# A vision block on one core: two row maxima and one weight split in another order

**Profile.** One profiled execution on the slowest core, in us unless ns is written; L12 is line 12 of the kernel. 1 busy time (PEld: TensorE's weight loads), 2 busy tenths in 40 slices (PEclk: granted clock), 3 DMA queues, 4 the chain that ended last, 5 costly groups with the idle time before them and its releaser, 6 DMA issues.

```text
span 233.9 us, 5028 instructions
## 1 busy us (share of the span) xinstructions
PE 208.5 (89%) x2074; PEld 196.1 (84%) x2074; DVE 161.5 (69%) x268; ACT 97.3 (42%) x177; POOL 75.5 (32%) x78
## 2 busy tenths in 40 slices
PE   0155969999996999999999999999999999999994
PEld 0034759999785679999999999999989999999994
DVE  1788897762886777712246726737998979998872
ACT  3687859956774135673411715326320031000000
POOL 1151799000575243141273865706900000000000
PEclk9999999999999999999999999999999999999999
DMA  6999000000000002014049960400220210000003
GB/s 196 264 317 387 12 3 1 0 3 0 3 6 3 3 1 91 3 69 137 5 150 235 223 246 0 182 0 1 92 90 3 90 59 35 0 0 3 0 0 104
DMA packets 5598, 17.64 MB, mean 75 GB/s; under 512 B 997, under 2 KB 1832, under 8 KB 5320
## 3 DMA queue, kind: packets, MB, share of 16 engines
q1 hardware_dynamic: 5576, 17.32, 23.9%
HBM read 16.66 MB, written 0.67 MB: 74 GB/s over the span
## 4 chain that ended last, share of the span: by engine, by line
PE 76%; DVE 14%; issue 4%; DMA 3%; ACT 1%; SPq 1%; POOL 0%; DVEq 0%
PE ps L257 20%; PE ps L259 19%; PE ps L258 19%; PE ps L1236 4%; PE ps L1395 4%; DMA tw<-tok_weight 3%; PE ps L1443 2%; DVE rden L935 2%; PE ps L1279 2%; DVE stat L812 2%; PE ps L1254 1%; PE ps L1266 1%; PE ps L1423 1%; PE ps L1293 1%; DVE vT L1035 1%
## 5 line engine op out<-in xcount | busy, mean ns | idle before, releaser
L1071 DVE TENSOR_TENSOR gx<-maskb,oT 128x1184 fp32r<-128x1184 uint8 x32 | 45.3, 1442 | 5.1 <-PE ps L259 5.1
L1035 DVE COPY_PREDICATED vT<-maskb,ps 128x592 f32<-128x592 uint8 x28 | 23.3, 832 | 26.1 <-PE ps L259 26.1
L257 PE MATMUL ps<-x2hi,velo 128*128 128x296 f32 x128 | 39.6, 309 | 0.4 <-DVE vT L1035 0.4
L257 PE MATMUL ps<-gx,oelo 128*128 128x296 f32 x128 | 38.5, 300 | 0.0
L259 PE MATMUL ps<-gx,oehi 128*128 128x296 f32 x128 | 38.3, 299 | 0.0
L259 PE MATMUL ps<-x2hi,vehi 128*128 128x296 f32 x128 | 38.2, 298 | 0.0
L258 PE MATMUL ps<-gx,oehi 128*128 128x296 f32 x128 | 38.1, 298 | 0.0
L258 PE MATMUL ps<-x2lo,vehi 128*128 128x296 f32 x128 | 38.0, 297 | 0.0
L257 PEld LDWEIGHTS ps<-x2hi,velo 128*128 128x128 f32 x128 | 24.1, 188 | 0.7 <-DVE vT L1035 0.6
L258 PEld LDWEIGHTS ps<-x2lo,vehi 128*128 128x128 f32 x128 | 24.2, 189 | 0.0
L258 PEld LDWEIGHTS ps<-gx,oehi 128*128 128x128 f32 x128 | 24.1, 189 | 0.0
(11 more groups left out here) (149 smaller groups left out, 490.8 us busy)
## 6 DMA issues: line engine op xcount, KB each, us to landing
veraw<-value_w SPq DMA_DIRECT2D x8, 512.0 KB, 4.4
oeraw<-output_w SPq DMA_DIRECT2D x8, 512.0 KB, 3.8
maskb<-mask_rows SPq DMA_DIRECT2D x8, 296.0 KB, 7.4
xp<-x_rows SPq DMA_DIRECT2D x6, 336.0 KB, 9.2
wqraw<-w_qkv SPq DMA_DIRECT2D x1, 1280.0 KB, 13.4
w2raw<-w_qkgate SPq DMA_DIRECT2D x1, 1088.0 KB, 15.6
tw<-tok_weight SPq DMA_DIRECT2D x1, 768.0 KB, 7.8
out<-yo SPq DMA_DIRECT2D x4, 148.0 KB, 1.9
```

The source lines that it names most:

```text
L257: pe.matmul(o, llo, rhi, start=start, stop=False)
L1035: dve.copy_predicated(by_half(vT[:, c, 0:T]), by_half(maskb[:, c * NE + e]), ps[:, VB[n % 2]:VB[n % 2] + 2, 0:HALF]).then_inc(sm["sel_read ...
L1071: dve.tensor_tensor(gx[:, k % NGR].rearrange("p a b t -> p a (b t)"), bcast(maskb[:, k], 1, 2), oT[:, c].bitcast(F32), ALU.mult).then_inc( ...
```

**Starting point.**

- median of three runs: 238.08 us (235.97 to 238.49)
- the profiled execution, its own time: 235.97 us
- its span in the profile: 233.9 us
- busy: TensorE, its weight loads: 89%, 84%
- busy: VectorE, ScalarE, GpSimd: 69%, 42%, 32%
- chain that ended last: TensorE, VectorE, issue, DMA, ScalarE: 76%, 14%, 4%, 3%, 1%
- granted TensorE clock: 1.0 throughout

**Reference program.**

```
# x: 16 images, 36 patches each of 768 numbers (+ class token = 37 rows); D = 256
xn = patches * rsqrt(mean(patches**2) + 1e-6)                  # per row
xq = clip(round(xn * 127/absmax(xn)), -128, 127) * absmax(xn)/127
wq = clip(round(w / mean|w|), -1, 1) * mean|w|                 # ternary weight
h  = concat([cls, xq @ wq.T]) + pos
h  = h + attention(layernorm(h))        # 16 heads; rotated scores over unrotated denominators
n2 = layernorm(h)
values = gate * (n2 @ value_experts[chosen])                   # 8 heads, 1 of 8 experts per row and head
h  = h + sum_heads(gate * (softmax(causal(q k.T)) @ values) @ output_experts[chosen])
```

**Change tried.** In VectorE's program `absmax(2)` goes from ahead of the wait for the weight's total to behind the clipping of the weight, and `absmax(4)` from ahead of `quantised(2)` to behind it and the small weight scale. In the table `OE_LO_AT` the fourth unit goes from step 26 to step 25, which on GpSimd sets it ahead of `probabilities(3)`.

```diff
         OE_HI_AT = [8, 12, 22, 24, 26]
-        OE_LO_AT = [9, 13, 23, 26]
+        OE_LO_AT = [9, 13, 23, 25]
...
             quantised(1)
-            absmax(2)
             dve.wait_ge(sm["tot_ps"], 1)
             step("wscale", dve.tensor_scalar(small[:, 1:2], ps[:, 6, 0:1], 1.0 / (D * DIN), Q_EPS, ALU.mult, ALU.max))
             step("wscale", dve.reciprocal(small[:, 2:3], small[:, 1:2]))
             step("clip_t", dve.tensor_scalar(tw[:], tw[:], small[:, 2:3], 1.0, ALU.mult, ALU.min))
             dve.tensor_scalar(tw[:], tw[:], -1.0, ROUND, ALU.max, ALU.add).then_inc(sm["tern_pre"], 1)
+            absmax(2)
             quant_scales([2])
             absmax(3)
             quant_scales([3])
-            absmax(4)
             quantised(2)
             step("wscale", dve.tensor_scalar(small[:, 3:4], small[:, 1:2], 1.0 / 127.0, None, ALU.mult))
+            absmax(4)
             absmax(5)
             quant_scales([4, 5])
```

**Forecast.** VectorE was taken to set the pace until about 34 us, then almost only TensorE. The terms 0.0 + 0.5 + 0.0 gave +0.5 us (0.2%), so 238.5 us, between 236.0 and 239.8; within 1% had chance 0.90.

**Outcome.** The changed kernel is slower by 0.76%, about 1.8 us. The ratio leaves out the slow executions, at a lower granted clock, which the two medians include.

A forecast was written before the change was run, and what follows sets the result against it.

The forecast's parts named there:

- The weight path is ahead of the moved maximum and stays; moving it out of the gap starts nothing earlier: VectorE's quantising stage: absmax(2) ran in a gap with 0.32 us idle before the weight's total; moving it gains nothing.
- The rival, that the maximum of group 2 holds the weight path up in other executions: Third block of x lands over 1 us later; the move gives 1 to 2.5 us back; faster by over 1%: 0.05.
- The moved maximum costs VectorE 0.87 us: absmax(2) behind the weight clipping on VectorE: its 0.94 us less 0.07 us overlap with the instruction ahead.
- The later scale of group 2 costs ScalarE nothing: Quantising stage: scale ready near 17.1 us instead of 16.2, but ScalarE takes it only at 17.18, after the ternary copy.
- The waiting ahead of the quantising of group 3 absorbs part; 0.5 us stay: quantised(3) on VectorE moves from 21.60, after 0.26 us of waiting, to near 22.1 us; about 0.5 us reaches the end.
- The last probabilities come 2.4 us later, 0.5 us ahead of their transpose; that costs nothing, or a few tenths: Late on GpSimd: probabilities delayed behind output unit 3's low half, still before TensorE's transpose at 169.96 us; summed as 0.0.
- The split and the probabilities are both in hand, so they end together near 169.4 us in either order: Late on GpSimd: swapping output unit 3's low half and the last probabilities leaves the pair's end near 169.4 us.

**Why the prediction had the direction right and the size too small.**

The prediction forecast +0.5 us and a time of 238.5 us between 236.0 and 239.8. Measured were +0.76%, about 1.8 us, and 239.19 us. The forecast rise of 0.2% lies outside the interval of the measured one, 0.53% to 0.97%. The main cause is the one that it priced at nothing: with GpSimd's order changed alone the kernel was 0.58% slower [0.23%, 0.93%], about 1.4 us by the times, and the trace was 0.95 us longer from TensorE's arrival at the last transpose of probabilities to the end. The two row maxima alone gave 0.22% [-0.11%, 0.55%], and 0.70 us in the trace of their stage. The two add up to the whole within the noise; as their intervals overlap, that the first is the larger part rests on the traces too.

- **The weight path is ahead of the moved maximum and stays; moving it out of the gap starts nothing earlier: right.** VectorE idled 1.17 us for the weight's total instead of 0.32, and the first clipping began 0.39 us behind the first use of the total in both kernels. The rival, that the maximum of group 2 holds the weight path up in other executions, would have made the kernel faster; the times show none of it.
- **The moved maximum costs VectorE 0.87 us: the size was off.** It cost 1.04 us, and 1.06 us when it was moved without the maximum of group 4 (9.31 us for 8.25 from the first use of the total to the quantising of group 3, and a kernel 0.53% slower [0.15%, 0.92%]). Where it was, its result had been ready for long; now the scale stands right behind it and starts 0.10 us after the reduce ends (16.91 against 16.81), where independent instructions overlap by 0.07 to 0.09 us.
- **The later scale of group 2 costs ScalarE nothing: off by 0.18 us.** ScalarE took it 4.01 us behind the first use of the total (17.55 - 13.54) for 3.83 before (17.18 - 13.35), now after the scale and not after the ternary copy. VectorE came to the quantising of group 2 without idling, so this was not what held it up.
- **The waiting ahead of the quantising of group 3 absorbs part; 0.5 us stay: right in kind, 0.70 us in size.** From the first use of the total to the quantising of group 3 it is 8.95 us for 8.25, with the whole change and with the maxima alone. The missing 0.2 us is the underpriced reduce above. That this delay reaches the end in full fits the spans below; the times of the maxima alone (0.22%, 0.5 us) don't exclude zero.
- **The last probabilities come 2.4 us later, 0.5 us ahead of their transpose; that costs nothing, or a few tenths: this step failed.** They came about 4.5 us later (5.6 us on the trace, which runs 1.1 us late there already), and the transpose waited 1.49 us. Their earliest end was worked out from durations that they had in the old place, 0.24 us for the small product ahead of them and 1.18 us for the probabilities. In the new place VectorE carries out two products of a byte mask and a float32 tensor at the same time, and GpSimd's two instructions took 1.38 and 2.20 us. When one of these two products was moved a step later as well, the probabilities took 1.17 us and TensorE's wait from 1.46 to 0.44 us; with that product moved and GpSimd's order left as it was, the stretch to the end was only 0.28 us shorter than before. The sign was there to be read: in the profile before, two of the same products took 4.45 us where a free one takes 1.38, while GpSimd was splitting a weight.
- **The split and the probabilities are both in hand, so they end together near 169.4 us in either order: wrong for the same reason.** In the new order GpSimd came to the end of the pair at 172.66 us, 3.3 us later, of which 1.1 us is the later start and 1.14 + 1.02 us the stretching of its two instructions.
- The wait of 1.49 us lengthened the stretch from TensorE's arrival to the end by 0.93 us (64.87 for 63.94) and not by all of itself. A wait of 0.37 us for VectorE's next selection went away behind it: the two products were no longer held up by the weight split, and the selection ended 1.1 us behind TensorE's arrival at the transpose (172.36 against 171.23) for 2.7 before. TensorE, later by 1.49 us itself, would have found it ready in either case. The last 0.2 us stay open.

That the time fell near the forecast is in part luck: the forecast was set on 238.08 us, the median of three runs before, where twenty runs gave 237.16. Set on that, the same +0.5 us would have given 237.7 us for 239.19.

What remains: the spans of the profiled executions differ by 2.2 us, of which 0.70 is the quantising stage, 0.93 lies behind TensorE's arrival at the late transpose and 0.19 is the total's later start. The remaining 0.38 us lies between the quantising of group 3 and that arrival. This distance was 148.36 us before and 148.74 with the whole change; among the other edits it went up to 149.04 us, and it was 148.93 us with one of the two products moved alone, an edit that acts only in its last microseconds, so single executions don't tell whether the 0.38 us belongs to the change.

Both inputs of such a VectorE product lie in SBUF, and a GpSimd instruction of 0.24 us took 1.38 us beside one. This trace agrees with the Trainium skill, page "SBUF — State Buffer", section "Who interferes with whom": the second SBUF input of a VectorE instruction comes through a read port that GpSimd's reads share, and of two such instructions the one that comes second is blocked until the first has finished.

**What to carry to other kernels.**

A swap of two instructions on one engine moves each beside other work of the other engines, so their durations have to be taken as they are beside that work, and a slack of 0.5 us must be held against the longest instruction that may block them (here 1.4 us, and two of them stood there). A GpSimd result that TensorE waits for belongs ahead of bulk work that nobody wants for long, all the more where VectorE is about to start float32 products with both inputs in SBUF. A reduce that stands in a gap of its engine is free there; in a chain it costs its whole length and the hand-over to what reads it.

**What the runs showed of the hardware.**

- GpSimd's instructions and VectorE's products of a byte mask and a float32 tensor (`gx`, 1.37 us when free) excluded each other instead of sharing. Where GpSimd's weight split ran first, the `gx` product ended 1.25 us after the split did: at 171.18 behind 169.93 us with the second product moved alone, and at 169.88 behind 168.63 us with GpSimd's order changed as well. Its row counts the blocked time as busy: 3.15 and 1.72 us.
- They took turns. With both edits the blocked product ran ahead of GpSimd's next instruction, so the small product of 0.24 us ended 0.09 us behind it (169.97 against 169.88) and shows 1.38 us. With two products in a row the probabilities (1.18 us when free) ended 1.04 us behind the second, at 172.66 for 171.62 us.
- A like stretching stands in the quantising stage. GpSimd's power of one column, 0.55 us elsewhere, took 1.79 us while VectorE clipped the token weight. The timelines of GpSimd and VectorE before:

```profile
12.60 0.55 POOL L432 TENSOR_TENSOR rrms<-msq,half_neg 111x1 f32<-111x1 f32 x1
14.00 1.79 POOL L432 TENSOR_TENSOR rrms<-msq,half_neg 111x1 f32<-111x1 f32 x1
...
13.74 1.02 DVE L857 TENSOR_SCALAR tw<-tw,small 128x1536 f32<-128x1536 f32 x1
14.80 0.96 DVE L858 TENSOR_SCALAR tw<-tw 128x1536 f32<-128x1536 f32 x1
```

It ended at 15.79 us, 0.03 us behind the second clipping, though there is a gap of 0.04 us between the two. With the whole change it took 1.93 us and ended 0.03 us behind the second clipping again. What shut it out is not shown, as no run here moves the clippings away from it. It held nothing up: this root, of group 3, was wanted at 17.25 us.
